# Causal attention on eight cores: the softmax sums are inverted by way of memory three head pairs late, and the steps and products around a pair's end are reordered

## The diff under test

The two products that turn the sums and spread their inverses leave TensorE and the three PSUM tiles. The row of sums now goes from U to memory (dend) and comes back as 128 by 8; VectorE inverts it, the inverses go to memory (rcd) and come back spread over 64 partitions (DENB), and GpSimd scales the context. These steps stand up to three pairs behind, with three buffers for U. The small products of the maximum are written into columns of score tiles that a diagonal step leaves free, so a pair takes no tile beyond its score tiles, and the diagonal steps come first in a pair. The products into PD start 10 steps behind the pair's end instead of 8, and leave a gap of three steps at a pair's end. The context is copied out of PD in one instruction instead of two. The ring of probabilities has 41 places instead of 42. The four transfers of xs_init move from the first down projection to the attention's pairs 16 to 19.

```diff
-NPR = 42
+NPR = 41
...
-    for _grp in range(_u + 1):
+    for _grp in [_u] + list(range(_u)):
...
+LAG = 10
 PVC = [0] * (NSTEP + 1)
 for _x in range(NSTEP):
     _P = STEPS[_x][0]
     _n = pend(_P) - PSTART[_P]
-    _m = pend(_P + 1) - PSTART[_P + 1] if _P + 1 < NPAIR else _n
-    _g = pend(_P) + 8 + (_x - PSTART[_P]) * _m // _n
+    _m = (pend(_P + 1) - PSTART[_P + 1] if _P + 1 < NPAIR else _n) - 3
+    _g = pend(_P) + LAG + (_x - PSTART[_P]) * _m // _n
     for _h in range(_g, NSTEP + 1):
         PVC[_h] = _x + 1
 PVC[NSTEP] = NSTEP
-W_AT = {pend(P) + 5: P for P in range(NPAIR)}
+TURN_AT = {pend(P) + 2: P for P in range(NPAIR - 1)}
+SPREAD_AT = {pend(P) + 5: P for P in range(NPAIR - 1)}
+W_AT = {pend(P) + 6: P for P in range(NPAIR - 1)}
 U_AT = {}
 for _P in range(NPAIR - 2):
     U_AT[min(g for g in range(NSTEP + 1) if PVC[g] >= pend(_P))] = _P
-TILES = []
...
+RI_AT = {pend(P + 2) + 6: P for P in range(NPAIR - 3)}
+TURN_AT[NSTEP] = NPAIR - 1
+SPREAD_AT[NSTEP + 1] = NPAIR - 1
...
         def store_context(P):
             u, hp = P // 8, P % 8
-            e.wait_ge(s.v_ct, P + 1)
+            e.wait_ge(s.p_ct, P + 1)
             e.dma_start(out=ctd.ap()[u].rearrange("(h d) c t -> d c h t", h=2)[:, hp, :, :],
                         in_=CTS[0:64, P % 2, :].rearrange("p (h t) -> p h t", h=2)).then_inc(cts[P % 2], 16)
+        def turn_sums(P):
+            e.wait_ge(s.a_u, P + 1)
+            e.dma_start(out=dend.ap()[P:P + 1, :], in_=U[64:65, P % 3, :]).then_inc(dn[P % 2], 16)
+            e.wait_ge(dn[P % 2], nth(P, 2))
+            if P >= 2:
+                e.wait_ge(s.v_ri, P - 1)
+            e.dma_start(out=DT[:, P % 2, :], in_=dend.ap()[P].rearrange("(p c) -> p c", c=8)).then_inc(dt[P % 2], 16)
+        def store_inverse(P):
+            e.wait_ge(s.v_ri, P + 1)
+            e.dma_start(out=rcd.ap()[P].rearrange("(p c) -> p c", c=8), in_=RCP[:, P % 2, :]).then_inc(rcs[P % 2], 16)
+        def spread_inverse(P):
+            e.wait_ge(rcs[P % 2], nth(P, 2))
+            if P >= 1:
+                e.wait_ge(s.p_ct, P)
+            e.dma_start(out=DENB[0:64, :], in_=rcd.ap()[P:P + 1, :].to_broadcast([64, 1024])).then_inc(s.db, 16)
         for P in range(NPAIR):
             if P + 2 < NPAIR:
                 load_kq(P + 2)
-            if P > 1:
-                store_context(P - 2)
+            if P >= 3:
+                store_inverse(P - 3)
+            if P >= 2:
+                turn_sums(P - 2)
+            if P >= 3:
+                spread_inverse(P - 3)
+            if P >= 4:
+                store_context(P - 4)
+            if 16 <= P < 20:
+                n = NSLOT // 4
+                e.dma_start(out=xs.ap()[n * (P - 16):n * (P - 15), :],
+                            in_=dr["xs_init"].ap()[n * (P - 16):n * (P - 15), :]).then_inc(s.xi, 16)
...
+        store_inverse(NPAIR - 3)
+        turn_sums(NPAIR - 2)
+        spread_inverse(NPAIR - 3)
+        turn_sums(NPAIR - 1)
+        store_context(NPAIR - 4)
+        store_inverse(NPAIR - 2)
+        spread_inverse(NPAIR - 2)
+        store_inverse(NPAIR - 1)
+        store_context(NPAIR - 3)
+        spread_inverse(NPAIR - 1)
         store_context(NPAIR - 2)
         store_context(NPAIR - 1)
         load_ct(3)
...
-            if 2 <= t < 6:
-                n = NSLOT // 4
-                e.dma_start(out=xs.ap()[n * (t - 2):n * (t - 1), :],
-                            in_=dr["xs_init"].ap()[n * (t - 2):n * (t - 1), :]).then_inc(s.xi, 16)
...
+        def scale_context(P):
+            e.wait_ge(s.db, 16 * (P + 1))
+            e.wait_ge(s.a_u, P + 1)
+            if P >= 2:
+                e.wait_ge(cts[P % 2], nth(P - 2, 2))
+            e.tensor_mul(CTS[0:64, P % 2, :], U[0:64, P % 3, :], DENB[0:64, :]).then_inc(s.p_ct, 1)
         for P in range(NPAIR):
             weigh_values(P)
+            if P >= 3:
+                scale_context(P - 3)
...
+        for P in range(NPAIR - 3, NPAIR):
+            scale_context(P)
...
-        def turn_maximum(n, P):
+        def tile_free(g):
+            if g >= 3:
+                e.wait_ge(s.a_exp, g - 2)
+        def turn_maximum(g, P):
             e.wait_ge(s.v_mc, P + 1)
-            tile_free(n)
-            e.transpose((PA, PB, PC)[n % 3].ap().bitcast(BF16)[0:1, 0:128], MC[:, P % 2:P % 2 + 1],
-                        IDENT[:, :]).then_inc(s.t_ma, 1)
-        def spread_maximum(n, P):
+            return e.transpose((PA, PB, PC)[g % 3].ap().bitcast(BF16)[0:1, 0:128], MC[:, P % 2:P % 2 + 1], IDENT[:, :])
+        def spread_maximum(g, P):
             e.wait_ge(s.v_mk, 2 * P + 1)
-            tile_free(n)
-            e.matmul((PA, PB, PC)[n % 3][:, 0:1], ONESB[0:1, :], MS[0:1, P % 2:P % 2 + 1],
-                     start=True, stop=True).then_inc(s.t_mb, 1)
-        def turn_sums(n, P):
-            e.wait_ge(s.a_u, 2 * P + 2)
-            tile_free(n)
-            for c in range(8):
-                q = e.matmul((PA, PB, PC)[n % 3][:, c:c + 1], U[64:65, P % 2, 128 * c:128 * (c + 1)], ONEF[64:65, 0:1],
-                             start=True, stop=True, tile_position=(64, 0))
-            q.then_inc(s.t_sm, 1)
-        def spread_inverse(n, P):
-            e.wait_ge(s.v_ri, P + 1)
-            tile_free(n)
-            for c in range(8):
-                q = e.matmul((PA, PB, PC)[n % 3][0:64, 128 * c:128 * (c + 1)],
-                             RCP[:, P % 2, c:c + 1].to_broadcast([128, 64]), IDF[:, :], start=True, stop=True)
-            q.then_inc(s.t_iv, 1)
+            return e.matmul((PA, PB, PC)[g % 3][:, 0:1], ONESB[0:1, :], MS[0:1, P % 2:P % 2 + 1], start=True, stop=True)
         def scores(g):
             P, half, j, jj = STEPS[g]
             w0 = 128 * max(jj, 0)
             if g == PSTART[P]:
                 e.wait_ge(kq[P % 2], 48 * (P // 2 + 1))
-            tile_free(TILE_OF[g])
-            ps = (PA, PB, PC)[TILE_OF[g] % 3]
+            tile_free(g)
+            ps = (PA, PB, PC)[g % 3]
             for par in range(2):
                 r0 = 64 * par
                 q = e.matmul(ps[:, 512 * par + w0:512 * (par + 1)], KB[r0:r0 + 64, P % 2, half, 128 * j:128 * (j + 1)],
...
                 for par in range(2):
                     q = e.matmul(ps[:, 512 * par + w0:512 * par + w0 + 128], IDENT[:, :], MASKB[:, half, :],
                                  start=False, stop=True)
+            if g in TURN_AT:
+                q = turn_maximum(g, TURN_AT[g])
+            if g in SPREAD_AT:
+                q = spread_maximum(g, SPREAD_AT[g])
             q.then_inc(s.t_s, 1)
...
-        for n, (kind, i) in enumerate(TILES):
-            if kind == "scores":
-                for x in range(PVC[i - 1] if i > 0 else 0, PVC[i]):
-                    weigh(x)
-                scores(i)
-            elif kind == "turn":
-                turn_maximum(n, i)
-            elif kind == "spread":
-                spread_maximum(n, i)
-                if i == NPAIR - 1:
-                    for x in range(PVC[NSTEP - 1], pend(NPAIR - 2)):
-                        weigh(x)
-            elif kind == "sums":
-                if i == NPAIR - 1:
-                    for x in range(PSTART[NPAIR - 1], NSTEP):
-                        weigh(x)
-                turn_sums(n, i)
-            else:
-                spread_inverse(n, i)
+        for g in range(NSTEP):
+            for x in range(PVC[g - 1] if g > 0 else 0, PVC[g]):
+                weigh(x)
+            scores(g)
+        tile_free(NSTEP)
+        turn_maximum(NSTEP, NPAIR - 1).then_inc(s.t_s, 1)
+        tile_free(NSTEP + 1)
+        spread_maximum(NSTEP + 1, NPAIR - 1).then_inc(s.t_s, 1)
+        for x in range(PVC[NSTEP - 1], NSTEP):
+            weigh(x)
...
         def take_context(P):
             e.wait_ge(s.t_pv, pend(P))
-            if P >= 2:
-                e.wait_ge(s.v_ct, P - 1)
-            for par in range(2):
-                e.copy(U[0:65, P % 2, 512 * par:512 * (par + 1)], PD[0:65, 512 * par:512 * (par + 1)]).then_inc(s.a_u, 1)
+            if P >= 3:
+                e.wait_ge(s.p_ct, P - 2)
+            e.copy(U[0:65, P % 3, :], PD[0:65, :]).then_inc(s.a_u, 1)
...
-        def maximum_of_row(n, P):
-            e.wait_ge(s.t_ma, P + 1)
-            e.tensor_reduce(MS[0:1, P % 2:P % 2 + 1], (PA, PB, PC)[n % 3].ap().bitcast(BF16)[0:1, 0:128],
-                            axis=AXX, op=ALU.min).then_inc(s.v_mk, 1)
-        def take_maximum(n, P):
-            e.wait_ge(s.t_mb, P + 1)
-            if P >= 2:
-                e.wait_ge(s.a_w, 2 * (P - 1))
-            e.tensor_copy(NEGM[:, P % 2:P % 2 + 1], (PA, PB, PC)[n % 3][:, 0:1]).then_inc(s.v_mk, 1)
-        def invert(n, P):
-            e.wait_ge(s.t_sm, P + 1)
-            if P >= 2:
-                e.wait_ge(s.t_iv, P - 1)
-            e.reciprocal(RCP[:, P % 2, :], (PA, PB, PC)[n % 3][:, 0:8]).then_inc(s.v_ri, 1)
-        def scale_context(n, P):
-            e.wait_ge(s.t_iv, P + 1)
-            if P >= 2:
```

(122 more changed lines are left out.)

## The computation

```python
h = _layernorm(x, axis=-1) * (1 + ca) + sa          # x: (4, 4096, 1024)
...                                                 # rms norm, q, k, v, rope
scores = jnp.einsum('bhqd,bhkd->bhqk', q, k) / math.sqrt(D_K)
scores = jnp.where(causal, scores, -jnp.inf)
probs = jax.nn.softmax(scores, axis=-1)
ctx = jnp.einsum('bhqk,bhkd->bhqd', probs, v)
attn_out = ctx @ wo.T
y = x + attn_out
...                                                 # h2, p1, gated feed-forward
x = x + ga * (y + ff)
x = x + gb * experts(_layernorm(x) * (1 + cb) + sb) # top 2 of 8 experts
```

## The kernel as it stood

| what | before |
|---|---|
| time, median of 3 runs | 3813.04 us (3803.24 to 4115.24) |
| profiled execution: its own time | 3792.27 us |
| span of the profiled core | 3790.7 us |
| whole span: TensorE busy, VectorE, ScalarE, GpSimd | 83%, 40%, 31%, 21% |
| 1400 to 1500 us (attention): TensorE, VectorE, ScalarE, GpSimd busy | 80.23, 76.38, 71.48, 19.27 us of 100 |
| 1400 to 1500 us: granted TensorE clock, DMA share | 0.83, 0.46 |
| 600 to 680 us (attention, shortest pairs): granted clock | 0.67 |
| 2000 to 2100 us (first down projection): TensorE busy, clock, DMA share | 77.90 us of 100, 0.89, 0.75 |
| attention, 860 to 1650 us: full-width maximum (L1310, PB) | 133 of them, 1215 ns each |

### Its profile

The page is one execution under the profiler, slowest core; times in us unless marked ns, Lnnn a source line. Parts: engine busy times, 40 slices in busy tenths (PEclk is TensorE's granted clock), DMA queues, the critical chain, the costliest instruction groups (busy, mean ns, idle before and its releaser), DMA issues.

```text
span 3790.7 us, 47891 instructions; the slowest of 8 cores (3764.8 to 3790.7 us)
## 1 busy us (share of the span) xinstructions
PE 3137.7 (83%) x16290; PEld 1556.6 (41%) x16290; DVE 1520.3 (40%) x2107; ACT 1191.6 (31%) x1698; POOL 782.3 (21%) x776
## 2 busy tenths in 40 slices
PE   1788767787787787748997699954999999999998
PEld 0333325333333333324443344422555555555554
DVE  1666633556767777714123311340222222222221
ACT  0444533555666776613110011001111111111110
POOL 1355431111121122210110000014222222222220
PEclk7898876666778788879998899977999999999999
DMA  9753544322333344377657844328999999999992
GB/s 169 156 159 113 125 87 85 71 59 64 78 84 86 85 94 92 76 171 216 112 99 145 215 75 78 95 92 237 252 233 243 241 240 250 234 231 237 223 234 50
DMA packets 140379, 557.89 MB, mean 147 GB/s; under 512 B 14960, under 2 KB 54000, under 8 KB 109424
## 3 DMA queue, kind: packets, MB, share of 16 engines
q0 software_dynamic: 69968, 393.49, 48.5%
q1 hardware_dynamic: 70176, 161.33, 14.5%
HBM read 675.47 MB, written 166.38 MB: 222 GB/s over the span
## 4 chain that ended last, share of the span: by engine, by line
PE 64%; DVE 9%; ACT 8%; DMA 8%; issue 7%; POOL 2%; SPq 2%; another core or an unknown queue 1%; DVEq 0%; ACTq 0%; POOLq 0%
PE PB L964 10%; PE PC L980 10%; PE PA L964 10%; PE PA L901 6%; PE PB L901 6%; ACT PR L1097 5%; DVE NM L1310 5%; PE PC L919 5%; PE PD L809 4%; DMA YT<-yd 2%; PE PC L769 2%; SPq L434 1%; PE PC L720 1%; DMA WM<-wmod 1%; PE PB L791 1%
## 5 line engine op out<-in xcount | busy, mean ns | idle before, releaser
L809 PE MATMUL PD<-PR,VW 128*65 128x512 bf16 (+3 forms) x1280 | 405.4, 410 | 77.7 <-ACT U L1079 76.3
L964 PE MATMUL PB<-XT,RING 128*128 128x384 bf16 x2304 | 400.1, 327 | 9.2 <-DVE HE L1546 9.2
L964 PE MATMUL PA<-XT,RING 128*128 128x384 bf16 x2304 | 397.9, 326 | 2.1 <-ACT XT L1145 1.4
L980 PE MATMUL PC<-RING,HE 128*128 128x512 bf16 x1728 | 375.9, 379 | 1.6 <-DVE HE L1546 1.6
L579 POOL TENSOR_TENSOR VW<-V,VW 128x512 bf16<-128x512 bf16 x160 | 163.5, 1049 | 906.4 <-ACT VW L1070 906.4
L964 PEld LDWEIGHTS PB<-XT,RING 128*128 128x128 bf16 x2304 | 226.0, 98 | 159.9 <-issue 12.2
L964 PEld LDWEIGHTS PA<-XT,RING 128*128 128x128 bf16 x2304 | 225.3, 98 | 153.2 <-issue 2.7
L919 PE MATMUL PC<-W,HID 128*128 128x512 bf16 x1024 | 235.8, 391 | 50.1 <-DVE X L1375 33.1
L1097 ACT ACTIVATE PR<-PA,NM 128x1024 bf16<-128x1024 f32 (+3 forms) x224 | 223.1, 996 | 171.8 <-DVE NM L1310 162.1
L1310 DVE TENSOR_REDUCE NM<-PA 128x1 f32<-128x1024 f32 (+3 forms) x224 | 239.6, 1070 | 93.5 <-PE PA L795 54.6
L1310 DVE TENSOR_REDUCE NM<-PB 128x1 f32<-128x1024 f32 (+3 forms) x224 | 236.2, 1054 | 93.0 <-PE PB L791 46.2
(11 more groups left out here) (222 smaller groups left out, 3695.7 us busy)
## 6 DMA issues: line engine op xcount, KB each, us to landing
wbf<-wexp POOLq DMA_DIRECT2D x64, 1024.0 KB, 10.0
W<-w POOLq DMA_DIRECT2D x80, 512.0 KB, 5.4
xs<-xs_init SPq DMA_DIRECT2D x4, 3483.0 KB, 42.0
XSB<-xs SPq DMA_DIRECT2D x18, 774.0 KB
WM<-wmod POOLq DMA_DIRECT2D x12, 1024.0 KB, 42.9
X<-x_own SPq DMA_DIRECT2D x16, 512.0 KB, 9.2
hd<-HN SPq DMA_DIRECT2D x16, 512.0 KB, 7.4
kd<-STG SPq DMA_DIRECT2D x64, 128.0 KB
```

The lines of the kernel that those rows point to most:

```text
L809: q = e.matmul(PD[0:65, 512 * par + w0:512 * (par + 1)], VW[:, P % 2, half, j, 65 * par:65 * (par + 1)], PR[:, x % NPR, par, w0:512], star ...
L964: q = e.matmul((PA, PB)[n % 2][:, 512 * half:512 * half + TB], RING[:, slot, c0:c0 + 128], XT[:, b % 2, k, :], start=(k == 0), stop=(k == 7))
L980: q = e.matmul(PC[:, 512 * n:512 * (n + 1)], HE[:, f, 128 * t:128 * (t + 1)], RING[:, slot, c0:c0 + 512], start=(f == 0), stop=(f == 15))
```

## Measured

Run time went down by 5.0%.

The kernel after took 3620.62 us (median of four; 3603.17 us for the profiled execution) against 3808.14 us, the median of the kernel before in the same comparison. The ratio is 0.9501, with a 95% interval of 0.9448 to 0.9555: about 5% faster, 188 us by the medians. Some executions of a kernel fall into a slower state, mostly with a lower granted clock on some of the cores; the medians count them, while the ratios, and the differences that are said to go by means, leave them out.

A forecast was written before the change was run, and what follows sets the result against it. The prediction took VectorE's maximum to set the pace in a pair's steady stretch, but not around its end. 3808 - 170 - 65 - 30 + 60 + 15 gave about 3620 us, shaded to 3640, 80% range 3540 to 3745.

The forecast's parts named there:

- The sums and inverses cost 5.4 us a pair, 170 us: Attention: VectorE's waits and work at sums and inverses, 5.4 us a pair, leave the loop; 170 us saved over 32 pairs.
- the whole boundary at 11.5 us: Attention, a pair of 32 steps: 47.6 us against some 36 us priced by neighbouring steps, about 11.5 us for the boundary.
- Another 65 us from the maximum's tiles and the gap: Attention: about 2 us a pair, 65 us, saved at the maximum's two tiles and the gap while PD is copied.
- The fills hold the sums and cost the attention 60 us: Attention: fills queued with keys, sums and inverses may hold the inversion, and so VectorE, for 60 us in all.
- The down projection gains 30 us: First down projection: the four fills leave it, where a load waited behind one; about 30 us saved.
- The drain grows by 15 us: After the last pair: more trips through memory, an estimated 15 us more.
- the way to the other side: Attention: each pair waits about 8 us for memory trips, fills cost 100 us; near 3830 us; slower given 0.04.
- shaded its sum by 20 us: Whole kernel: sum of about 3620 us raised to 3640, since short pairs leave little time for their memory trips.

The follow-up runs named there:

- the kernel with both corrections: The kernel after, with the fills back in the first down projection and the reciprocal two steps before the next pair's end: 3532.02 us, ratio 0.9295.

## Review

### Why the prediction was right

The main cause of the gain is that the two products on the softmax sums (one turns them into columns, one spreads their inverses) left TensorE and the loop of three PSUM tiles, and with them what VectorE did in between. With that alone done to the kernel before (the context left unnormalized, no trip through memory), the kernel took 3608.16 us against 3809.18 us, and the attention from first to last pair end fell from 1063.2 to 869.3 us, by 193.9 us. The products were not small. Each is written as eight matmuls, but the profile of the kernel before has 16 TensorE instructions for each; these are the rows of the pairs whose tile was PC (11 of them, 860 to 1650 us; busy time, mean ns):

```profile
L769 PE MATMUL PC<-ONEF,U 1*128 1x1 f32 x176 | 37.6, 339 | 1.5 <-ACT U L1079 1.5
...
L778 PE MATMUL PC<-IDF,RCP 128*64 128x128 f32 x176 | 32.2, 360 | 0.6 <-DVE RCP L1296 0.6
```

Over all 32 pairs TensorE was busy with the two for 110.8 and 96.9 us, 6.5 us a pair, and VectorE waited 96.9 and 72.7 us behind them. The 6.3 us a pair that went (193.9 us over the 31 pairs between the two ends) are about TensorE's time for them. VectorE's own 1.4 us a pair for the reciprocal and the scaling went with it; no run took out the one without the other, nor the tiles' turns without the products.

The whole change takes more than that out of the loop and gives a good part of it back in waits for its own trips through memory. Step by step, each row adding to the one above:

| kernel (first to last pair end, profiled) | attention, us | step |
|---|---|---|
| before | 1063.2 | |
| without the sums' products, reciprocal and scaling | 869.3 | -193.9 |
| and lag of 10, gap of three steps | 833.8 | -35.5 |
| and diagonal first, maximum's products in free columns, one copy of PD, ring of 41, sums by way of memory with a late reciprocal (two steps before a pair's end) | 778.5 | -55.3 |
| reciprocal at the seventh step of a pair, as in the change | 829.7 | +51.2 |
| fills in the attention (the four transfers into the experts' row table): the kernel after | 898.7 | +69.0 |

Point by point:

- **The sums and inverses cost 5.4 us a pair, 170 us.** Right, and somewhat low: 193.9 us, 6.3 us a pair. The prediction priced them by VectorE's waits and work at those two tiles; the trace shows that what VectorE waited for was TensorE's own time for the products. Another part of a pair's boundary had other causes, as the prediction had it. It put the whole boundary at 11.5 us, but its own terms, 24 steps at 1.13 us and 8 us for the diagonal, add up to 35 us and not 36, which leaves 12.5 us; pairs of 32 steps fell from 47.6 to 41.0 us without the sums' products and to 37.8 us with the gap, the new order, the fills back and the late reciprocal as well.
- **Another 65 us from the maximum's tiles and the gap.** Right in kind and low: 90.8 us (55.3 and 35.5). The gap works through TensorE's wait for the copy out of PD, the tile in which the context is summed: 73.2 us without it and 1.5 us with it. What the order, the free columns and the single copy bring each was not separated; the 55.3 us are net of the trips that a late reciprocal doesn't hide, and the granted clock differs between the two kernels as well (below).
- **The fills hold the sums and cost the attention 60 us.** Right: 69.0 us. With only the fills put back into the down projection the four pairs fell from about 47.5 us to about 31 us each, and the whole kernel from 3620.62 to 3586.22 us.
- **The down projection gains 30 us.** Right: 35.6 us, where TensorE's wait of 33.1 us for VectorE is gone.
- **The drain grows by 15 us.** Right in kind: 21.6 us from the last pair's end to the feed-forward.
- **What the sum left out.** The ordinary trips, with no fill in front of them. The prediction only put them as the way to the other side (8 us a pair) and shaded its sum by 20 us for them. They cost 51.2 us: with the fills put back, taking the reciprocal two steps before the pair's end instead of at the seventh step brought 3586.22 down to 3532.02 us.

That the time came out so near (3640 us forecast, 3620.62 us measured) is partly luck. The gain in the loop was some 50 us larger than put (285 against 235 us), and the price of the trips, fills included, was some 40 us larger (120 us against 60 and the shading of 20); these two misses cancelled.

The wait at the reciprocal is also a lesson in reading waits. With the fills put back it was 111.7 us in the attention. The late reciprocal took 93.2 us of it away, and the attention got only 51.2 us shorter: VectorE's waits for score tiles grew from 72 to 117 us meanwhile.

The granted clock rose as well. Its mean between 860 and 1300 us was 0.74 before, 0.84 without the sums' products, 0.82 with the lag and the gap added, 0.77 in the kernel after, and 0.92 with the fills back and the late reciprocal. The same window holds other pairs in each kernel, and what part of the gain comes with the clock isn't separated. The rows for the kernels before, after, and with the fills back and the late reciprocal (window, length, busy time and count of TensorE, its loads, VectorE, ScalarE, GpSimd, then clock, DMA share and GB/s):

```profile
860.00:1300.00 440.00, 348.71 (x1623) 152.87 (x1622) 300.87 (x326) 275.11 (x315) 80.19 (x90) 0.74 0.33 77
```

```profile
860.00:1300.00 440.00, 293.31 (x1323) 91.29 (x1324) 302.49 (x330) 300.75 (x321) 113.83 (x111) 0.77 0.77 122
```

```profile
860.00:1300.00 440.00, 353.37 (x1700) 114.18 (x1698) 392.27 (x423) 386.12 (x410) 141.19 (x139) 0.92 0.68 119
```

### What to carry to other kernels

Look up what a helper product costs on TensorE before calling it small: turning 1024 sums into columns and spreading their inverses, in float32, took TensorE 6.5 us a pair here, and taking both out of the loop, with VectorE's work between them, brought 6.3 us a pair. When work goes out by way of memory, put the in-order engine's use of it as late as the buffers allow: that brought 51.2 us of attention. Keep large transfers away from the time in which the same queue carries small ones that an engine waits for: four transfers of 3.5 MB each, moved to where they would fill idle time, held 4 KB trips for 23 to 26 us and took 69 us from one stage to give 36 us to another. Whether another queue would have helped as well was not tried. A wait in the trace is no measure of what its removal brings: 93.2 us less wait at one line were worth 51.2 us.

### What the runs showed of the hardware

The trip of 4 KB through memory, from the issue of the write to that of the read, which waits for it, took 1.3 to 3.0 us in most pairs of the kernel after, but 22.8 to 26.0 us behind a fill in the same queue, and 8.6 to 14.4 us in the longest pairs of the kernel with both corrections, where it stands behind just-issued loads of keys. The eight float32 products that turn a pair's sums stand in the profile of the kernel before as 16 TensorE instructions of 237 to 369 ns each. GpSimd's scaling of 64 by 1024 float32 took 2.34 us, and beside it VectorE kept a maximum every 1.13 us, as in this stretch of the kernel with both corrections, in which the scaling ran from 1185.33 to 1187.66 us:

```profile
1185.79 1.22 DVE L1300 TENSOR_REDUCE NM<-PB 128x1 f32<-128x1024 f32 x1
1186.92 1.22 DVE L1300 TENSOR_REDUCE NM<-PC 128x1 f32<-128x1024 f32 x1
1188.05 1.22 DVE L1300 TENSOR_REDUCE NM<-PA 128x1 f32<-128x1024 f32 x1
```
